# Local attention: the order of TensorE's work in odd groups, and the product with V one group later

### What does this kernel compute?

```python
bq = q.reshape(b, h, w, WINDOW, d) * QK_SCALE
...
bk, bv = (look_around(bk), look_around(bv))
...
sim = jnp.einsum('bhwid,bhwjd->bhwij', bq, bk)
...
mask = (i < j) | (i > j + WINDOW) | (j == -1)
sim = jnp.where(mask, -jnp.finfo(sim.dtype).max, sim)
attn = jax.nn.softmax(sim, axis=-1)
out = jnp.einsum('bhwij,bhwjd->bhwid', attn, bv)
```

### What was edited?

Odd groups get the order V, turn, scores; even groups keep scores, turn, V. The product with V is of the group four back instead of three, the ring of turned windows in SBUF has 8 places instead of 4, VectorE's order in odd groups begins with its copies, and ScalarE copies the output five groups later instead of four. A new helper writes the two orders out.

```diff
--- before.py
+++ after.py
@@ -102,6 +102,14 @@
 
     for i in range(count * steps + max(lag for lag, _ in parts)):
         for lag, fn in parts:
+            if 0 <= i - lag < count * steps:
+                fn((i - lag) // steps, (i - lag) % steps)
+
+
+def mirrored(count, steps, even, odd):
+
+    for i in range(count * steps + max(lag for lag, _ in even + odd)):
+        for lag, fn in odd if i % 2 else even:
             if 0 <= i - lag < count * steps:
                 fn((i - lag) // steps, (i - lag) % steps)
 
@@ -1110,7 +1118,7 @@
 
 def stage_local_attention(nc, name, front, q_s, k_s, v_s, r_s, oT_s, scale, ahead):
 
-    PAIRS, hd, R, PT_R = 4, 64, 8, 4
+    PAIRS, hd, R, PT_R = 4, 64, 8, 8
     ST = B * NT
     TWOS = ST // 2
     keys = [(max(u - 1, 0), u + 1) for u in range(NT)]
@@ -1271,7 +1279,8 @@
 
                 return lambda it, i: (step(it, 2 * i), step(it, 2 * i + 1))
 
-            written_out(t, PAIRS, TWOS, ((0, scores), (2, both(turn)), (3, both(values)), (2, turn_sums)))
+            mirrored(PAIRS, TWOS, ((0, scores), (2, both(turn)), (4, both(values))),
+                     ((4, both(values)), (2, both(turn)), (0, scores), (2, turn_sums)))
 
         @block.vector
         def _(v):
@@ -1317,7 +1326,7 @@
                 v.wait_ge(r_out, it * (B * 16) + (b + 1) * 16)
                 v.tensor_copy(R16[:, b % 2, :], pt[0][0:2 * NT, 0:P]).then_inc(r_moved, 1)
 
-            written_out(v, PAIRS, TWOS, ((0, mask), (1, invert), (2, move), (2, move_sums)))
+            mirrored(PAIRS, TWOS, ((0, mask), (1, invert), (2, move)), ((2, move), (0, mask), (1, invert), (2, move_sums)))
 
         @block.scalar
         def _(a):
@@ -1354,7 +1363,7 @@
                 a.activation(OT[:, b, half * CH:(half + 1) * CH], o_ps[half][:], ACT.Copy).then_inc(o_moved, 1)
 
             first, second = (lambda it, i: exp(it, 2 * i)), (lambda it, i: exp(it, 2 * i + 1))
-            written_out(a, PAIRS, TWOS, ((4, move_o), (0, first), (2, move), (0, second)))
+            written_out(a, PAIRS, TWOS, ((5, move_o), (0, first), (2, move), (0, second)))
 
 
 def stage_local_out(nc, name, front, oT_s, out, res, ahead):
```

### What does the profiler show before the change?

One profiled execution on the slowest core, in us unless ns is written; L12 is line 12 of the kernel. 1 busy time (PEld: TensorE's weight loads), 2 busy tenths in 40 slices (PEclk: granted clock), 3 DMA queues, 4 the chain that ended last, 5 costly groups with the idle time before them and its releaser, 6 DMA issues. The chain is left out here.

```text
span 7050.5 us, 109795 instructions
## 1 busy us (share of the span) xinstructions
PE 5968.4 (85%) x31088; PEld 3289.8 (47%) x31088; DVE 4615.3 (65%) x11769; ACT 2689.3 (38%) x6018; POOL 1334.0 (19%) x1065
## 2 busy tenths in 40 slices
PE   6799869989988987999962779978996888998989
PEld 2344334755466542222232543344553456554755
DVE  5666567734764558999968559974336775457736
ACT  0166614712364212666630125531110364224711
POOL 1211116100531011000000015530003531025100
PEclk9799979999999987999985889988998999999999
DMA  5333255662456434333322211124222456235641
GB/s 151 92 77 77 66 149 159 199 206 80 137 180 214 132 107 121 84 95 82 90 87 65 90 71 37 38 85 112 68 64 84 139 174 216 83 97 160 202 151 57
DMA packets 914741, 807.22 MB, mean 114 GB/s; under 512 B 241904, under 2 KB 770249, under 8 KB 913993
## 3 DMA queue, kind: packets, MB, share of 16 engines
q1 hardware_dynamic: 502200, 507.31, 24.9%
q10 hardware_dynamic: 389888, 274.83, 12.5%
q0 software_dynamic: 22144, 18.99, 0.8%
HBM read 506.25 MB, written 316.67 MB: 117 GB/s over the span
## 5 line engine op out<-in xcount | busy, mean ns | idle before, releaser
L1795 ACT ACTIVATE Catt_E<-Catt_t 128x512 f32<-128x512 f32 x1024 | 571.9, 596 | 266.6 <-DVE Catt_t L1758 206.0
L1744 DVE CUSTOM_DVE_ANT_0 Catt_S<-Catt_s,Catt_win 128x1024 f32<-128x1024 f32 x512 | 621.4, 1215 | 4.6 <-DMA Catt_win<-skewed 2.7
L1744 DVE CUSTOM_DVE_ANT_0 Aatt_S<-Aatt_s,Aatt_win 128x128 f32<-128x128 f32 (+7 forms) x512 | 373.4, 757 | 188.3 <-PE Aatt_s L1662 183.9
L1795 ACT ACTIVATE Aatt_E<-Aatt_t 128x512 f32<-128x512 f32 (+3 forms) x768 | 335.3, 493 | 217.7 <-PE Aatt_t L1695 139.6
L2791 PE MATMUL scan_cum<-scan_X,scan_upto 128*128 128x512 f32 x512 | 266.0, 610 | 21.5 <-DVE scan_X L2860 19.8
L2789 PE MATMUL scan_cum<-scan_X,scan_after 128*128 128x512 f32 x448 | 240.4, 619 | 40.5 <-DVE scan_pi L2871 40.5
L1692 PE MATMUL Catt_t<-Catt_Q,Catt_K 123*128 123x512 bf16 x768 | 240.9, 381 | 22.4 <-ACT Catt_E L1795 11.2
L1714 PE MATMUL Catt_o<-Catt_E,Catt_V 128*32 128x256 f32 x3072 | 244.8, 391 | 14.1 <-ACT Catt_O L1803 14.1
L1662 PE MATMUL Catt_s<-Catt_K,Catt_Q 96*128 96x512 bf16 x768 | 238.3, 393 | 2.5 <-DVE Catt_nmax L1744 2.3
L1758 DVE TENSOR_TENSOR Catt_t<-Catt_t,Catt_near 128x256 f32<-128x256 f32 (+2 forms) x480 | 211.0, 454 | 41.4 <-PE Catt_t L1692 41.0
L3059 ACT ACTIVATE moe_sg<-moe_g 128x512 f32<-128x512 f32 x80 | 47.8, 597 | 364.7 <-PE moe_u L3002 364.6
(11 more groups left out here) (782 smaller groups left out, 14638.0 us busy)
## 6 DMA issues: line engine op xcount, KB each, us to landing
area<-oT_s SPq DMA_DIRECT2D x32, 1024.0 KB, 6.5
area<-rows SPq DMA_DIRECT2D x36, 512.0 KB, 7.4
area<-rows SPq DMA_DIRECT2D x256, 64.0 KB, 1.9
moe_cb<-c_s SPq DMA_DIRECT2D x16, 1024.0 KB
skewed<-lines POOLq DMA_DIRECT2D x8, 1920.0 KB
Catt_win<-skewed SPq DMA_DIRECT2D x16, 960.0 KB, 4.9
rec<-state_in_r ACTq DMA_DIRECT2D x32, 416.0 KB, 2.4
area<-rec SPq DMA_DIRECT2D x64, 208.0 KB, 2.5
```

The source lines that it names most:

```text
L1744: v.tensor_tensor_reduce(out=S[:, j % 2, 0:w], in0=s_ps[j % 2][:, 0:w], in1=win[:, 0 if causal else h, w0:w0 + w], scale=-1.0, scalar=BIG, ...
L1795: a.activation(E[:, kb % NB, h, lo:hi], bank(it, n)[:, 0:hi - lo], ACT.Exp, scale=scale).then_inc(exped, 1)
```

### What were the times without the change?

| | |
|---|---|
| time, median of 3 runs | 7055.9 us (7049.6 to 7056.37) |
| the profiled execution's own time | 7052.2 us |
| span of its trace | 7050.5 us |
| TensorE busy, share of the span | 5968.4 us, 85% |
| VectorE busy | 4615.3 us, 65% |
| ScalarE busy | 2689.3 us, 38% |
| mean granted TensorE clock | 0.926 |

### Did it help?

The kernel now needs 0.73% more time.

| | before | after |
|---|---|---|
| time, median | 7056.14 us (4 runs, 7049.6 to 7060.66) | 7104.45 us (4 runs, 7096.68 to 7113.18) |
| ratio to before | | 1.0073, interval 1.006 to 1.0086 |
| profiled execution's own time | 7052.2 us | 7113.18 us |
| span of its trace | 7050.5 us | 7111.5 us |
| eight windows of a sequence (one of 16 in a stage) | 12.46 us | 13.22 us |

A forecast was written before the change was run, and what follows sets the result against it. TensorE sets the pace at 6.03 us for two groups, but a loop through ScalarE's late copy takes 6.4; the 0.37 us difference, 32 times in four stages, adds 47 us: 7100 us, range 7050 to 7130.

The forecast's parts named there:

- What the junctions are worth: TensorE's weight-load stops between kinds of products: four instead of six in two groups, saving 0.33 to 0.50 us.
- a loop behind the bunched exponentials: From odd scores through mask, exponentials, output copy and ScalarE's copy to the next odd scores: 6.5 us, 6.4 on average.
- this one loop: ScalarE's copy loop makes TensorE wait in every two groups: 0.37 us, 32 times in four stages, +47 us.
- The size of both periods: Two groups take 193 / 32 = 6.03 us before the change and 6.4 us after it.
- The drain: At each stage's end, V one group later lengthens the drain by under 1 us a stage.
- The way to the other side: ScalarE's copy comes in time and two missing junctions pay fully: 53 us, ending at 7003 us; chance of faster 0.18.

### Why was the prediction right, and where its picture was too simple?

The forecast was 7100 us with 7050 to 7130, slower with a chance of 0.74; the measured time is 7104.45 us, and the ratio 1.0073 (1.006 to 1.0086).

**The main cause.** The odd groups' new order puts the scores of an odd group and of the next even group side by side. VectorE and ScalarE then have eight masks and eight exponentials in one bunch, and the copies that empty PSUM, which their programs place behind masks and exponentials, come late. In the eight windows of a sequence TensorE waits 0.49 us for VectorE's copy of a turned (transposed) window, 0.48 us for ScalarE's, and 0.76 us for VectorE's copy of the turned sums. That is 1.73 us, while the order saves 0.95 to 0.97 us. Eight windows took 13.22 us instead of 12.46; the difference of 0.76 us, 64 times in the network, is 49 us, where 48 were measured. It is shown by runs: with the old order and only the later V the kernel took 7048.55 us beside 7051.04 before (ratio 0.9999), and with the new order and all three copies placed first it took 7026.67 us (ratio 0.9965), with eight windows in 11.51 us instead of 13.22. Each of the three waits left the trace when its copy was placed first.

**What the junctions are worth: right.** A junction is the stop of TensorE's weight loads where two kinds of products meet. The prediction said that two groups lose two of six junctions, worth 0.33 to 0.50 us. With the copies out of the way, eight windows took 11.51 us against 12.46, so 0.48 us for two groups. The Trainium skill, "TensorEngine Tiling (Array Packing)", section Key Properties, says that changing the tiling mode drains TensorE. The trace agrees: its weight loads stand still for 0.17 or 0.33 us where scores (64 by 128), transposes (128 by 128) and products with V (128 by 64) meet, and the rows show no stop where two groups' products of one form meet.

**That a loop behind the bunched exponentials is longer than TensorE's work: right, for half of the groups.** The prediction summed a loop from the odd group's scores through ScalarE's copy to the next scores of an odd group, 6.5 us (its terms add up to 6.55), 6.4 on average, for two groups. A sequence's eight windows are two such pairs of groups, and in one of them the sums are turned too. The pair without the sums measured 6.39 us (1301.95 to 1308.34), and by the same steps: 1.36 us to the mask, 0.53 to the exponential, 1.98 for four of them, 1.24 for the output copy and two narrow exponentials, 0.58 for the copy and 0.70 to the next scores.

**That this one loop holds every pair of groups: wrong.** This is the step that failed. In the other pair, with the sums, TensorE took 6.82 us (1308.34 to 1315.16). ScalarE's copy was in time there: it was over at 1314.26 us, and TensorE's turning from 1314.14 ran on without a break. What came late was VectorE's copy of the turned sums, behind the odd group's masks, which the prediction never looked at. It also took ScalarE's copy for the only late one in the first pair, where VectorE's was late as well. With ScalarE's copy alone placed first the kernel took 7067.51 us, 35 us less than after the change, and not the 100 us less that a single loop would give. With VectorE's copies alone placed first it took 7097.78 us, no clear gain, since ScalarE's copy then held both pairs.

**The size of both periods: too small by the same amount.** The prediction took 193 us / 32 = 6.03 us for two groups before. That window begins with the first product with V, when the scores of the first groups are already made, so it does not hold all the work of 64 groups. In the steady stretch two groups took 12.46 / 2 = 6.23 us before and 13.22 / 2 = 6.61 us after. The forecast's 6.03 and 6.4 are both 0.2 us low, and only their difference, 0.37, was right (0.38). So the good sum owes something to luck: one loop was applied to both pairs, where in one of them another copy made the longer period, and the error of one period cancelled that of the other.

**The drain: too small to be seen.** The prediction gave the later V up to 4 us in four stages. Alone it made a ratio of 0.9999 (0.9989 to 1.0009), an interval in which 4 us more would still lie; so this term is neither shown nor refuted.

**The way to the other side** was priced at 53 us less than before, if ScalarE's copy came in time. That alone was not enough (7067.51 us). The kernel with all copies first took 7026.67 us beside 7051.04, 24 us less. Its steady pace would give 64 x 0.95 = 61 us less, but loads of keys were not there when the faster TensorE wanted them: 30.3 us of such waits in the execution that was traced, which took 7010.82 us. The 16 us between this one and the median stay open.

### What carries over to other kernels?

Before work of one form is put together on one engine, write down what the engines behind it must do between the two, in their own program order: the instructions that empty a PSUM buffer which is soon needed again belong ahead of the bunch, not behind it. Follow every buffer's loop, not only the first that looks too long, since late copies hide behind one another: here ScalarE's copy placed first gave 35 us, VectorE's copies alone gave no clear gain, and both together gave 76 us. And read a period from one repeat of the steady state, not from a window divided by a count of groups.

### What did the runs show of the hardware?

- The releaser that a trace prints for a wait on several semaphores can be the wrong one each time: the wait of 1.09 us was put down to ScalarE's exponential, while moving one VectorE copy of 0.27 us ahead of four masks took it to 0.33 us, and moving other copies left it.
- VectorE did not take the copy of the sums forward: the sums were turned by 1309.69 us and copied at 1311.09, behind four masks. With that copy placed ahead of the masks in VectorE's program the wait for it was gone. The Trainium skill, "PSUM — Partial Sum Buffer", section Engine vs sequencer instructions, calls the queues of ScalarE and VectorE strict FIFO, and this row agrees.
- With eight windows at 11.51 instead of 12.46 us, loads of keys of 512 KB that never held the kernel before held it 23 times, for up to 3.3 us. Why they came late was not tried. In the program a load may start only when the products with V of that sequence in the previous pair of heads are done, which the later V moves back by a group; with the later V and the old order one wait of 0.5 us for keys shows, so the later V alone hardly makes them late.
